# Three score banks, paired context products and the experts' weighted sum on GpSimd, in a fused macaron block

## Chip, cores and metric

One core of a Trainium2 chip runs the whole program in one launch. The metric is the device time of one execution in microseconds, the median of several runs. Engines: TensorE (PE; its weight loads are PEld), VectorE (DVE), ScalarE (ACT), GpSimd (POOL), SyncE (SP, here the DMA queue).

## What is computed

A macaron transformer block on x of shape (8, 512, 128), float32: half a mixture of experts, attention, half the same mixture again.

```python
x = x + 0.5 * ffn(layernorm(x))
x = x + attn(layernorm(x))          # 16 heads of 8, bias on q, k, v, o
x = x + 0.5 * ffn(layernorm(x))
# ffn(x): logits = x @ Wg; top 2 of 8 experts, softmax over the two = combine
#   sum_e combine_e * (relu(x @ W1_e + b1_e) @ W2_e + b2_e) + relu(x @ Ws1 + bs1) @ Ws2 + bs2
# attn(x): softmax(q @ k.T / sqrt(8)) @ v @ Wo + bo, per batch entry of 512 tokens
```

## The kernel before

Each engine has its own stream of instructions, written by hand, and semaphores between them. The program runs through shared experts and routing, 23 blocks of 512 sorted rows of the routed experts (to about 305 us), the attention (to about 865 us) and the second mixture. The experts' results lie in DRAM as rows in token order, two for each token; `sp_pick` (L863) loads them, 512 KB for each batch entry, into `picked`, and `dve_combine` (L759) adds them to X, each row times its gate, in eight 128x128 instructions, one each odd step below 16.

The attention is a software pipeline in rounds t = -2 to 9, one for each of the 8 batch entries and a lead-in and a tail; rounds 2 to 5 are a hardware loop of two rounds. A round has 64 steps: four groups g of four heads, four tiles of 128 tokens, four heads r. In step s of round t:

- TensorE computes `scores_t` (L934), keys by queries, for entry t. ScalarE turns it into `probs` by an exponential (`prob`, L1026). The row maxima are in the product already, as extra rows of q and k.
- TensorE computes `scores` (L923), queries by keys, 32 steps ahead. Only VectorE's maximum reads it (`maxima`, L1089).
- Once in four steps TensorE multiplies four heads' probs with v (`context`, L946), four matmuls of 32 columns that run beside each other in four column groups and add up over the four key tiles in one bank.
- The dictionary MISC places the small products of other entries at fixed steps (logits at 2, turned context at 10, 26, 43, 58, o at 18, v at 28, q at 35, k at 46, counts at 50, maxima's transposes at 6, 22, 39, 54), all through one bank. VectorE adds statistics and norm of entry t+2, and of entry t-1 for the second mixture, and top-2 and row numbers of entry t-2.

The eight PSUM banks are 2 for `scores_t`, 4 for `scores`, one for the context, one for MISC. The scores are handed over in pairs: the semaphore rises at each second one and VectorE takes the maxima of 1024 columns in one instruction; TensorE may write a pair when the pair two before has been read. `scores_t` of step s waits for the exponential of step s-2. `probs` is a ring of 8 tiles.

GpSimd in a round: rstd and bias of entry t+2 after VectorE's statistics (L470, L472, L1192), rstd of entry t-1, and at the end eight scatters (L772) and a copy (L1199) of entry t-2. SyncE issues the DMAs that stack q, k and maxima, and one pick.

The lines of `scores`, of the pair and of the waits:

```python
for j in {0: (s - 1,), 1: (), 2: (s - 2,), 3: (s - 2, s - 1)}[s % 4]:
    ahead, of = entry_ahead(t, j)
    if exists(ahead, BATCH):
        scores(ahead, of)
if s == 1 and exists(t - 1, BATCH):
    context(t - 1, 1 - par, G * QT - 1)
if s % R == 1 and s > R and exists(t, BATCH):
    context(t, par, s // R - 1)
```

Of the kernel before, what the change touches and what calls it, by code (L numbers as in the profile page):

```python
# [23 lines left out]
ALU = mybir.AluOpType  # L24
# [3 lines left out]
P = 128  # L28
# [26 lines left out]
def macaron(nc, x_in, Wq, bq, Wk, bk, Wv, bv, Wo, bo, Wg, W1, b1, W2, b2, Ws1, bs1, Ws2, bs2, out):  # L55
# [39 lines left out]
    with ctx:  # L95
# [77 lines left out]
        xnT = sb("xnT", [P, SEQ])  # L173
        RING = 8
        probs = sb("probs", [P, RING, SEQ])
        ctx_raw = sb("ctx_raw", [P, SEQ]); rden = sb("rden", [P, QT, R])
# [16 lines left out]
        for f in range(2):  # L193
# [4 lines left out]
            for kind, group in (("shared", sh), ("expert", ex)):  # L198
                s = sems(f"{kind}{f}", "h_ps relu h_hi h_lo h_used yT rows_ps rows")
                if kind == "expert":  # L200
# [5 lines left out]
                         "nmaxT_ps nmaxT turn_ps turned ctxT_ps ctxT o_ps added v_ps v xT_ps xT q_ps q k_ps k "  # L206
                         "qk_z qk_hi")
        kept = sem("kept")
# [662 lines left out]
        FIRST_ROUND, ROUNDS = -2, BATCH + 2  # L871
        ST_BANK, S_BANK, CTX_BANK, MISC_BANK = 0, 2, 6, 7
        STEPS = G * QT * R
# [38 lines left out]
        def heads(ap, r, rows):  # L912
            return ap[RP * r:RP * r + rows]

        def pe_attention(pe):
            def scores(b, j):

                g, qt, r = j // (QT * R), j // R % QT, j % R
                if j % (QT * R) == 0:
                    pe.wait_ge(stack_in[g % 2], 16 * (R + 2) * (G // 2 * b + g // 2 + 1))  # L920
                if j % 2 == 0:
                    wait(pe, at["s_read"], STEPS // 2 * b + j // 2 - 1)
                mm = pe.matmul(bank[:, S_BANK + j % 4, :], q_st[:, g, qt * P:(qt + 1) * P], k_st[:, g, r, :],  # L923
                               start=True, stop=True)
                if j % 2:
                    mm.then_inc(at["s_ps"], 1)

            def scores_t(b, s):

                g, kt, r = s // (QT * R), s // R % QT, s % R  # L930
                if s % (QT * R) == 0:
                    pe.wait_ge(nmax_in[g % 2], 16 * (G // 2 * b + g // 2 + 1))
                wait(pe, at["probs"], STEPS * b + s - 1)
                pe.matmul(bank[:, ST_BANK + s % 2, :], k_st[:, g, r, kt * P:(kt + 1) * P],  # L934
                          q_st[:, g, :], start=True, stop=True).then_inc(at["st_ps"], 1)

            def context(b, par, q):

                g, kt = q // QT, q % QT
                pe.wait_ge(at["probs"], STEPS * b + R * (q + 1))  # L940
                if q == 0:
                    pe.wait_ge(at["v"], b + 1)
                if kt == 0:
                    wait(pe, at["ctx_raw"], G * b + g)
                for r in range(R):
                    mm = pe.matmul(heads(bank, r, RP)[:, CTX_BANK, :], v_st[:, par, kt, g * R + r, :],  # L946
                                   probs[:, (R * q + r) % RING, :], start=kt == 0, stop=kt == QT - 1)
                mm.then_inc(at["pv_ps"], 1)
# [48 lines left out]
            def round_(t, par, half):  # L997
                for s in range(STEPS):
                    if exists(t, BATCH):
                        scores_t(t, s)  # L1000


                    for j in {0: (s - 1,), 1: (), 2: (s - 2,), 3: (s - 2, s - 1)}[s % 4]:
                        ahead, of = entry_ahead(t, j)
                        if exists(ahead, BATCH):
                            scores(ahead, of)
                    if s == 1 and exists(t - 1, BATCH):
                        context(t - 1, 1 - par, G * QT - 1)
                    if s % R == 1 and s > R and exists(t, BATCH):
                        context(t, par, s // R - 1)  # L1010
                    if s in MISC and present(t, *MISC[s]):
                        misc(t, par, s)
# [9 lines left out]
        def act_attention(act):  # L1022
            def prob(b, s):
                act.wait_ge(at["st_ps"], STEPS * b + s + 1)
                wait(act, at["pv_ps"], G * QT * b + s // R - 1)
                act.activation(probs[:, s % RING, :], bank[:, ST_BANK + s % 2, :], ACT.Exp).then_inc(at["probs"], 1)  # L1026

# [37 lines left out]
            def round_(t, par, half):  # L1065
                for s in range(STEPS):
                    if s == 4 and exists(t - 1, BATCH):
                        context_out(t - 1, G - 1)
                    if s % (QT * R) == 4 and s > QT * R and exists(t, BATCH):
                        context_out(t, s // (QT * R) - 1)  # L1070
                    if exists(t, BATCH):
                        prob(t, s)

# [9 lines left out]
        def dve_attention(dve):  # L1083
            def maxima(b, j):

                g, qt, r = j // (QT * R), j // R % QT, j % R
                dve.wait_ge(at["s_ps"], STEPS // 2 * b + j // 2 + 1)
                slot2 = S_BANK + j % 4 - 1
                dve.tensor_reduce(nmax[:, g % 2, r - 1:r + 1, qt], bank[:, slot2:slot2 + 2, :],  # L1089
                                  AX.X, ALU.max, negate=True).then_inc(at["s_read"], 1)  # L1090

            def max_parts(b, g):

                n = G * b + g
                hi, lo = nmax_parts[:, g % 2, :, 0, :], nmax_parts[:, g % 2, :, 1, :]
                dve.wait_ge(at["s_read"], 2 * QT * (n + 1))
                wait(dve, at["nmaxT_ps"], n - 1)
# [46 lines left out]
            def round_(t, par, half):  # L1144
                for s in range(STEPS):
                    if exists(t + 2, BATCH):
                        if s % 2 and s < 4 * QT:
                            dve_combine(dve, rt[0], t + 2, par, half + 1, s // 2)
                        if 4 * QT < s <= 5 * QT:
                            dve_stats(dve, at, t + 2, par, s - 4 * QT - 1)  # L1150
                        if s == 5 * QT + 1:
# [15 lines left out]
                    if exists(t - 2, BATCH):  # L1167
                        if s in TOP_AT:
                            dve_top(dve, rt[1], t - 2, None, xr[:, par, :, :], TOP_AT.index(s) + 1)
                        if s in PLACE_AT:  # L1170
                            dve_place(dve, rt[1], t - 2, None, PLACE_AT.index(s) + 1)
                    if s % 4 in (0, 3):
                        j = s - 1 if s % 4 == 0 else s - 2
                        ahead, of = entry_ahead(t, j)
                        if exists(ahead, BATCH):
                            maxima(ahead, of)
                            if of % (QT * R) == QT * R - 1:
                                max_parts(ahead, of // (QT * R))
                    if s in MISC and MISC[s][0] not in ("ctxT", "v", "xT") and present(t, *MISC[s]):
# [4 lines left out]
        def pool_attention(pool):  # L1184
            pool.sem_inc(kept, 1)
            for t in range(FIRST_ROUND, ROUNDS):
                if t + 2 < BATCH:
                    pool_rstd(pool, at, t + 2, t % 2)

                    x = X[:, QT * (t + 2):QT * (t + 3), :]  # L1190
                    pool.wait_ge(at["xn"], QT * (t + 3))
# [9 lines left out]
        def sp_attention(sp):  # L1201
            def stack(b, par, g):
# [10 lines left out]
                elif g >= 2:  # L1213
                    sp.wait_ge(at["s_ps"], QT * R // 2 * (g - 2) + 1)
                sp.dma_start(q_st[0:MAX_ROW, g, :].bitcast(F32),
# [192 lines left out]
```

## Time and profile before

| | us |
|---|---|
| median of 3 runs (1119.91 to 1120.90) | 1120.41 |
| the profiled execution | 1123.19 |
| its span, first to last instruction | 1121.4 |
| attention, first pick to last exponential | about 309 to 860 |
| mean granted TensorE clock | 0.932 |

The profile is one execution on the chip. "Busy" of an engine counts the time that its instructions cover; matmuls are drawn with modelled ends and overlap. What the sequencers do (waits, registers) is not busy. An idle time is put down to the instruction whose semaphore ended it. Clock 1.00 is 2.4 GHz of TensorE, 0.50 is 1.2 GHz.

### The profile page before, as it was taken

How to read it: one execution, taken by the hardware profiler on the slowest of the kernel's cores; microseconds unless marked ns; L12 is line 12 of the kernel's file. 1: busy time of each engine (PE TensorE's matmuls, PEld its weight loads, DVE VectorE, ACT ScalarE, POOL GpSimd, SP SyncE). 2: the span in 40 equal slices, each digit the busy share in tenths (PEclk: the TensorE clock that was granted, in tenths of full speed). 3: DMA queues.
4: the chain of work that ended last, by engine and by line, in shares of the span. 5: the costliest groups of instructions: out<-in, count | busy, mean ns of one | idle time of the engine just before them, and what ended most of it. 6: DMA issues, size and time to landing. Idle time of an engine off the chain costs nothing. (4 is left out here: it accounts for less than half of the span.)

```text
span 1121.4 us, 19017 instructions
## 1 busy us (share of the span) xinstructions
PE 959.7 (86%) x4864; PEld 622.4 (55%) x4864; DVE 850.1 (76%) x1941; ACT 706.3 (63%) x1232; POOL 440.6 (39%) x443
## 2 busy tenths in 40 slices
PE   2789599999327899999999899999997579999986
PEld 2667377777213444455454545555543467777764
DVE  5867589999236778788787778878872569999868
ACT  0456478888211566666666566667665368888884
POOL 2777348888710000101302013130303616888840
PEclk9989789999756999999999899999999689999998
DMA  6113434454123213131413113131100344555325
GB/s 178 49 46 128 119 104 150 151 157 145 45 69 106 80 35 110 35 96 33 129 35 102 46 35 114 32 110 34 54 3 20 112 121 137 152 161 162 105 84 172
DMA packets 86883, 105.33 MB, mean 94 GB/s; under 512 B 14552, under 2 KB 52568, under 8 KB 86808
## 3 DMA queue, kind: packets, MB, share of 16 engines
q1 hardware_dynamic: 76824, 83.90, 25.2%
q0 software_dynamic: 9984, 20.60, 5.4%
q8 instruction: 27, 0.44, 0.2%
q14 instruction: 48, 0.39, 0.1%
HBM read 62.41 MB, written 41.45 MB: 93 GB/s over the span
## 5 line engine op out<-in xcount | busy, mean ns | idle before, releaser
L1026 ACT ACTIVATE sb_probs<-banks 128x512 f32<-128x512 f32 x512 | 289.3, 598 | 166.0 <-PE banks L934 156.4
L1089 DVE TENSOR_REDUCE sb_nmax<-banks 128x2 f32<-128x1024 f32 x256 | 305.5, 1218 | 28.6 <-PE banks L923 23.2
L934 PE MATMUL banks<-sb_xb,sb_xT 128*128 128x512 f32 x512 | 235.4, 462 | 8.3 <-ACT sb_probs L1026 6.9
L795 POOL DMA_INDIRECT expert_rows<-sb_y_rows,sb_result_i x184 | 196.8, 1070 | 50.3 <-issue 49.9
L923 PE MATMUL banks<-sb_xT,sb_xb 128*128 128x512 f32 x512 | 197.8, 426 | 20.5 <-DVE sb_nmax L1089 19.5
L706 DVE TENSOR_TENSOR sb_h_lo<-banks,sb_h_hi 128x512 fp32r<-128x512 f32 x248 | 165.4, 686 | 44.9 <-ACT sb_h_hi L409 44.2
L934 PEld LDWEIGHTS banks<-sb_xb,sb_xT 128*128 128x128 f32 x512 | 97.0, 190 | 154.5 <-ACT sb_probs L1026 137.3
L409 ACT ACTIVATE sb_h_hi<-banks 128x512 fp32r<-128x512 f32 x248 | 148.7, 599 | 13.7 <-PE banks L296 1.8
L470 POOL TENSOR_SCALAR sb_vare<-sb_mv 128x4 f32<-128x4 f32 x24 | 5.6, 232 | 354.6 <-DVE sb_mv L463 354.4
L946 PE MATMUL banks<-sb_probs,sb_v_st 128*32 128x512 f32 x1024 | 137.1, 607 | 6.1 <-ACT sb_ctx_raw L1031 3.9
L403 ACT ACTIVATE banks<-banks,sb_b_col 128x512 f32<-128x512 f32 x184 | 122.5, 666 | 30.7 <-PE banks L296 19.6
L923 PEld LDWEIGHTS banks<-sb_xT,sb_xb 128*128 128x128 f32 x512 | 100.4, 198 | 56.4 <-DVE sb_nmax L1089 35.6
L772 POOL DMA_INDIRECT sorted_rows<-sb_y_rows,sb_row_i x64 | 62.4, 976 | 97.6 <-DVE sb_row_i L541 80.4
L294 PE MATMUL banks<-sb_xb,sb_w_hi 128*128 128x512 f32 x184 | 85.7, 466 | 11.0 <-DVE sb_w_lo L690 5.5
L786 POOL TENSOR_TENSOR sb_w_lo<-sb_w_raw,sb_w_hi 128x512 fp32r<-128x512 f32 x46 | 59.8, 1300 | 57.8 <-DVE sb_w_hi L696 57.1
L295 PE MATMUL banks<-sb_xb,sb_w_hi 128*128 128x512 f32 x184 | 74.5, 405 | 0.0
L296 PE MATMUL banks<-sb_xb,sb_w_lo 128*128 128x512 f32 x184 | 74.1, 403 | 0.0
L772 POOL DMA_INDIRECT sorted_rows<-sb_xn,sb_row_i x64 | 62.8, 982 | 27.8 <-issue 17.9
L294 PE MATMUL banks<-sb_h_hi,sb_w_hi 128*128 128x512 f32 x184 | 73.2, 398 | 0.1
L296 PE MATMUL banks<-sb_h_hi,sb_w_lo 128*128 128x512 f32 x184 | 73.0, 397 | 0.0
L295 PE MATMUL banks<-sb_h_lo,sb_w_hi 128*128 128x512 f32 x184 | 72.3, 393 | 0.0
L403 ACT ACTIVATE banks<-banks,sb_bs_col 128x512 f32<-128x512 f32 x64 | 42.4, 662 | 25.4 <-PE banks L296 24.6
(169 smaller groups left out, 1536.9 us busy)
## 6 DMA issues: line engine op xcount, KB each, us to landing
sb_w_raw<-in_L_ffn_W_dram SPq DMA_DIRECT2D x92, 256.0 KB
sb_x_rows<-sorted_rows SPq DMA_DIRECT2D x46, 260.0 KB
sb_picked<-expert_rows SPq DMA_DIRECT2D x16, 512.0 KB, 4.7
sb_xb<-q_stacks SPq DMA_DIRECT2D x32, 192.0 KB
sb_xT<-k_stacks SPq DMA_DIRECT2D x128, 48.0 KB
sorted_rows<-sb_no_tokens SPq DMA_DIRECT2D x16, 260.0 KB, 2.5
q_stacks<-sb_qk_hi SPq DMA_DIRECT2D x14, 256.0 KB
k_stacks<-sb_qk_hi SPq DMA_DIRECT2D x14, 256.0 KB
```

Of the source, the lines that this page charges most:

```text
L294: pe.matmul(o, wh, xh, start=first, stop=False)
L295: pe.matmul(o, wh, xl, start=False, stop=False)
L296: return pe.matmul(o, wl, xh, start=False, stop=last)
L403: act.activation(bank[:, H_BANK + c, :], bank[:, H_BANK + c, :], ACT.Relu, bias=bias)\
L409: act.activation(h_hi[:, c, :], bank[:, H_BANK + c, :], ACT.Copy).then_inc(s["h_hi"], 1)
L706: dve.tensor_tensor(h_lo[:, c, :], bank[:, H_BANK + c, :], h_hi[:, c, :].bitcast(F32), ALU.subtract)\
L795: pool.indirect_dma_start(ys, bass.IndirectOffsetOnAxis(ap=result_i[:, par, j:j + 1], axis=0), y_rows[:, par, j, 0:D], None).then_inc(s["s ...
L923: mm = pe.matmul(bank[:, S_BANK + j % 4, :], q_st[:, g, qt * P:(qt + 1) * P], k_st[:, g, r, :], start=True, stop=True)
L934: pe.matmul(bank[:, ST_BANK + s % 2, :], k_st[:, g, r, kt * P:(kt + 1) * P], q_st[:, g, :], start=True, stop=True).then_inc(at["st_ps"], 1)
L946: mm = pe.matmul(heads(bank, r, RP)[:, CTX_BANK, :], v_st[:, par, kt, g * R + r, :], probs[:, (R * q + r) % RING, :], start=kt == 0, stop= ...
L1026: act.activation(probs[:, s % RING, :], bank[:, ST_BANK + s % 2, :], ACT.Exp).then_inc(at["probs"], 1)
L1089: dve.tensor_reduce(nmax[:, g % 2, r - 1:r + 1, qt], bank[:, slot2:slot2 + 2, :], AX.X, ALU.max, negate=True).then_inc(at["s_read"], 1)
```

## The change

1. Three banks for `scores_t` and three for `scores`. Each product has its own semaphore step; VectorE takes a maximum of 512 columns for every step, and TensorE may write when the product three before has been read. Step s issues `scores_t` and then `scores` of the same step. 64 steps are no multiple of three, so the bank follows step and parity of the round.
2. `context` is issued for two key tiles in a row, at each step with s % 8 = 2, and `probs` is a ring of 16 tiles: 10 of its own, and 6 that lie in the experts' weight and result buffers, free at that time. ScalarE copies the finished context at step 3 of 16 instead of 4.
3. The weighted sum leaves VectorE. GpSimd multiplies the picked rows by their gates in one 128x1024 instruction and adds them to X in two of 128x512, at the start of its part of the round; VectorE's statistics at step 17 wait for it. In the second mixture `dve_combine` stays.

```diff
@@ -171,8 +171,9 @@
-        RING = 8
-        probs = sb("probs", [P, RING, SEQ])
+        RING = 16
+        probs = sb("probs", [P, 10, SEQ])
@@ -869,7 +870,7 @@
-        ST_BANK, S_BANK, CTX_BANK, MISC_BANK = 0, 2, 6, 7
+        ST_BANK, S_BANK, CTX_BANK, MISC_BANK = 0, 3, 6, 7
@@ -912,26 +913,35 @@
         def heads(ap, r, rows):
...
+        def ring(s):
+            i = s % RING
+            return probs[:, i, :] if i < 10 else (w1_raw, w2_raw, yT)[(i - 10) // 2][:, i % 2, :]
+        def third(par, j):
+            return (j + par) % 3
+        def freed(par, b, j):
+            return STEPS * b + j - (1 if par == 0 and j < 2 else 2)
         def pe_attention(pe):
-            def scores(b, j):
+            def scores(b, par, j):
...
-                if j % 2 == 0:
-                    wait(pe, at["s_read"], STEPS // 2 * b + j // 2 - 1)
-                mm = pe.matmul(bank[:, S_BANK + j % 4, :], q_st[:, g, qt * P:(qt + 1) * P], k_st[:, g, r, :],
-                               start=True, stop=True)
-                if j % 2:
-                    mm.then_inc(at["s_ps"], 1)
-            def scores_t(b, s):
+                wait(pe, at["s_read"], freed(par, b, j))
+                pe.matmul(bank[:, S_BANK + third(par, j), :], q_st[:, g, qt * P:(qt + 1) * P], k_st[:, g, r, :],
+                          start=True, stop=True).then_inc(at["s_ps"], 1)
+            def scores_t(b, par, s):
...
-                wait(pe, at["probs"], STEPS * b + s - 1)
-                pe.matmul(bank[:, ST_BANK + s % 2, :], k_st[:, g, r, kt * P:(kt + 1) * P],
+                wait(pe, at["probs"], freed(par, b, s))
+                pe.matmul(bank[:, ST_BANK + third(par, s), :], k_st[:, g, r, kt * P:(kt + 1) * P],
@@ -944,7 +954,7 @@
-                                   probs[:, (R * q + r) % RING, :], start=kt == 0, stop=kt == QT - 1)
+                                   ring(R * q + r), start=kt == 0, stop=kt == QT - 1)
@@ -997,17 +1007,16 @@
             def round_(t, par, half):
...
-                        scores_t(t, s)
-                    for j in {0: (s - 1,), 1: (), 2: (s - 2,), 3: (s - 2, s - 1)}[s % 4]:
-                        ahead, of = entry_ahead(t, j)
-                        if exists(ahead, BATCH):
-                            scores(ahead, of)
-                    if s == 1 and exists(t - 1, BATCH):
-                        context(t - 1, 1 - par, G * QT - 1)
-                    if s % R == 1 and s > R and exists(t, BATCH):
-                        context(t, par, s // R - 1)
+                        scores_t(t, par, s)
+                    ahead, of = entry_ahead(t, s)
+                    if exists(ahead, BATCH):
+                        scores(ahead, par if s + 2 * QT * R < STEPS else 1 - par, of)
+                    if s % (2 * R) == 2:
+                        b, q, of_par = (t, s // R, par) if s > 2 else (t - 1, G * QT, 1 - par)
+                        if exists(b, BATCH):
+                            context(b, of_par, q - 2)
+                            context(b, of_par, q - 1)
@@ -1020,10 +1029,10 @@
         def act_attention(act):
-            def prob(b, s):
+            def prob(b, par, s):
...
-                wait(act, at["pv_ps"], G * QT * b + s // R - 1)
-                act.activation(probs[:, s % RING, :], bank[:, ST_BANK + s % 2, :], ACT.Exp).then_inc(at["probs"], 1)
+                wait(act, at["pv_ps"], G * QT * b + (s - RING) // R + 1)
+                act.activation(ring(s), bank[:, ST_BANK + third(par, s), :], ACT.Exp).then_inc(at["probs"], 1)
@@ -1064,12 +1073,12 @@
             def round_(t, par, half):
...
-                    if s == 4 and exists(t - 1, BATCH):
+                    if s == 3 and exists(t - 1, BATCH):
...
-                    if s % (QT * R) == 4 and s > QT * R and exists(t, BATCH):
+                    if s % (QT * R) == 3 and s > QT * R and exists(t, BATCH):
...
-                        prob(t, s)
+                        prob(t, par, s)
@@ -1081,19 +1090,18 @@
         def dve_attention(dve):
-            def maxima(b, j):
+            def maxima(b, par, j):
...
-                dve.wait_ge(at["s_ps"], STEPS // 2 * b + j // 2 + 1)
-                slot2 = S_BANK + j % 4 - 1
-                dve.tensor_reduce(nmax[:, g % 2, r - 1:r + 1, qt], bank[:, slot2:slot2 + 2, :],
+                dve.wait_ge(at["s_ps"], STEPS * b + j + 1)
+                dve.tensor_reduce(nmax[:, g % 2, r:r + 1, qt], bank[:, S_BANK + third(par, j):S_BANK + third(par, j) + 1, :],
...
             def max_parts(b, g):
...
-                dve.wait_ge(at["s_read"], 2 * QT * (n + 1))
+                dve.wait_ge(at["s_read"], QT * R * (n + 1))
@@ -1144,9 +1152,9 @@
             def round_(t, par, half):
...
-                        if s % 2 and s < 4 * QT:
-                            dve_combine(dve, rt[0], t + 2, par, half + 1, s // 2)
...
+                            if s == 4 * QT + 1:
+                                dve.wait_ge(rt[0]["combined"], 2 * QT * (t + 3))
@@ -1169,13 +1177,11 @@
-                    if s % 4 in (0, 3):
-                        j = s - 1 if s % 4 == 0 else s - 2
-                        ahead, of = entry_ahead(t, j)
-                        if exists(ahead, BATCH):
-                            maxima(ahead, of)
-                            if of % (QT * R) == QT * R - 1:
-                                max_parts(ahead, of // (QT * R))
+                    ahead, of = entry_ahead(t, s)
+                    if exists(ahead, BATCH):
+                        maxima(ahead, par if s + 2 * QT * R < STEPS else 1 - par, of)
+                        if of % (QT * R) == QT * R - 1:
+                            max_parts(ahead, of // (QT * R))
@@ -1185,9 +1191,18 @@
+                    b, rows = t + 2, picked[:, t % 2, :, :, :]
+                    x = X[:, QT * b:QT * (b + 1), :]
+                    gates = gate[:, :, QT * b:QT * (b + 1)].rearrange("p e q -> p q e")
+                    pool.wait_ge(rt[0]["picked"][b % 2], 16 * (b // 2 + 1))
+                    pool.tensor_tensor(rows, rows, gates.unsqueeze(3).to_broadcast([P, QT, 2, D]), ALU.mult)\
+                        .then_inc(at["weighed"], 1)
+                    pool.wait_ge(at["weighed"], 2 * b + 1)
+                    pool.tensor_tensor(x, x, rows[:, :, 0, :], ALU.add).then_inc(at["weighed"], 1)
+                    pool.wait_ge(at["weighed"], 2 * b + 2)
+                    pool.tensor_tensor(x, x, rows[:, :, 1, :], ALU.add).then_inc(rt[0]["combined"], 2 * QT)
...
-                    x = X[:, QT * (t + 2):QT * (t + 3), :]
@@ -1211,7 +1226,7 @@
-                    sp.wait_ge(at["s_ps"], QT * R // 2 * (g - 2) + 1)
+                    sp.wait_ge(at["s_ps"], QT * R * (g - 2) + 1)
```

TensorE's stream in the attention, from a context product on (L923 and L935 are `scores`, L934 and L944 `scores_t`, L946 and L956 `context`, L973 and L983 the turn). Before:

```order
L946 MATMUL banks<-sb_probs,sb_v_st 32x512 x4
L934 MATMUL banks<-sb_xb,sb_xT 128x512
L923 MATMUL banks<-sb_xT,sb_xb 128x512
L973 MATMUL banks<-sb_ident,sb_ctx_raw 128x128 x4
L934 MATMUL banks<-sb_xb,sb_xT 128x512
L923 MATMUL banks<-sb_xT,sb_xb 128x512 x2
L934 MATMUL banks<-sb_xb,sb_xT 128x512
L923 MATMUL banks<-sb_xT,sb_xb 128x512
L934 MATMUL banks<-sb_xb,sb_xT 128x512
L946 MATMUL banks<-sb_probs,sb_v_st 32x512 x4
```

And now, at a step with a pair and a turn:

```order
L935 MATMUL banks<-sb_xT,sb_xb 128x512
L956 MATMUL banks<-sb_probs,sb_v_st 32x512 x8
L983 MATMUL banks<-sb_ident,sb_ctx_raw 128x128 x4
L944 MATMUL banks<-sb_xb,sb_xT 128x512
L935 MATMUL banks<-sb_xT,sb_xb 128x512
L944 MATMUL banks<-sb_xb,sb_xT 128x512
L935 MATMUL banks<-sb_xT,sb_xb 128x512
```

The two products of four matmuls have become one run of eight, scores and scores_t alternate without a gap, and the turn stands right behind the pair.

GpSimd's stream over one round, after the copy of the round before. Before:

```order
L1199 COPY sb_xn<-sb_y_rows 128x520
L470 TENSOR_SCALAR sb_vare<-sb_mv 128x4
L472 TENSOR_TENSOR sb_rstd<-sb_vare,sb_neg_half 128x4
L1192 TENSOR_TENSOR sb_X<-sb_X,sb_bo_rows 128x512
L470 TENSOR_SCALAR sb_vare<-sb_mv 128x4
L472 TENSOR_TENSOR sb_rstd<-sb_vare,sb_neg_half 128x4
L772 DMA sorted_rows<-sb_y_rows,sb_row_i 40448x130 x8
```

And now:

```order
L1214 COPY sb_xn<-sb_y_rows 128x520
L1198 TENSOR_TENSOR sb_picked<-sb_picked,sb_gate 128x1024
L1201 TENSOR_TENSOR sb_X<-sb_X,sb_picked 128x512
L1203 TENSOR_TENSOR sb_X<-sb_X,sb_picked 128x512
L471 TENSOR_SCALAR sb_vare<-sb_mv 128x4
L473 TENSOR_TENSOR sb_rstd<-sb_vare,sb_neg_half 128x4
L1207 TENSOR_TENSOR sb_X<-sb_X,sb_bo_rows 128x512
L471 TENSOR_SCALAR sb_vare<-sb_mv 128x4
L473 TENSOR_TENSOR sb_rstd<-sb_vare,sb_neg_half 128x4
L773 DMA sorted_rows<-sb_y_rows,sb_row_i 40448x130 x8
```

Three instructions stand between the copy of one round and the variance of the next.

## Rows read from the trace of the kernel before

**Rows 1.** The page, busy time of each engine over the whole program
```profile
PE 959.7 (86%) x4864; PEld 622.4 (55%) x4864; DVE 850.1 (76%) x1941; ACT 706.3 (63%) x1232; POOL 440.6 (39%) x443
```
**Rows 2.** Busy time in 551 to 613 us, then granted clock, DMA share, GB/s
```profile
551.00:613.00 62.00, 59.16 (x331) 31.30 (x330) 51.78 (x112) 40.65 (x74) 11.26 (x13) 1.00 0.23 68
```
**Rows 3.** Groups of VectorE in 551 to 613 us | busy us, mean ns | idle before
```profile
L1089 DVE TENSOR_REDUCE sb_nmax<-banks 128x2 f32<-128x1024 f32 x32 | 38.3, 1217 | 1.8 <-PE banks L923 1.5 <-issue 0.2
L759 DVE SCALAR_TENSOR_TENSOR sb_X<-sb_picked,sb_gate,sb_X 128x128 f32 x8 | 2.8, 346 | 2.2 <-DMA sb_picked<-expert_rows 2.2
```
**Rows 4.** Waits of VectorE in 551 to 613 us: total, times, longest
```profile
DVE sb_qk_lo L1141 <- ACT sb_qk_hi L1063: 4.3, 2, 2.2
DVE sb_X L759 <- DMA sb_picked<-expert_rows: 2.2, 1, 2.2
DVE sb_nmax L1089 <- PE banks L923: 1.5, 3, 0.8
...
DVE sb_rden L1126 <- PE banks L973: 1.0, 2, 0.6
```
**Rows 5.** Timeline (start, length), ScalarE's bias on q, first and fourth round
```profile
400.08 0.66 ACT L1051 ACTIVATE banks<-banks,sb_bqs_col 128x512 f32<-128x512 f32 x1 [0.70 <-PE banks L994]
...
586.56 0.66 ACT L1051 ACTIVATE banks<-banks,sb_bqs_col 128x512 f32<-128x512 f32 x1 [0.70 <-PE banks L994]
```
**Rows 6.** Timeline of TensorE around one context product and one turn
```profile
575.05 0.40 PE L934 MATMUL banks<-sb_xb,sb_xT 128*128 128x512 f32 x1
575.38 1.06 PE L946 MATMUL banks<-sb_probs,sb_v_st 128*32 128x512 f32 x8
576.37 0.50 PE L934 MATMUL banks<-sb_xb,sb_xT 128*128 128x512 f32 x1
576.71 0.39 PE L923 MATMUL banks<-sb_xT,sb_xb 128*128 128x512 f32 x1
...
577.29 0.48 PE L934 MATMUL banks<-sb_xb,sb_xT 128*128 128x512 f32 x1
```
**Rows 7.** Timeline, two scores and the maximum that waits for the first
```profile
593.66 0.63 PE L923 MATMUL banks<-sb_xT,sb_xb 128*128 128x512 f32 x2
...
594.10 1.23 DVE L1089 TENSOR_REDUCE sb_nmax<-banks 128x2 f32<-128x1024 f32 x1 [0.42 <-PE banks L923]
```
**Rows 8.** Timeline of TensorE, the scores before and after the logits
```profile
552.82 0.39 PE L923 MATMUL banks<-sb_xT,sb_xb 128*128 128x512 f32 x1
...
554.30 0.48 PE L934 MATMUL banks<-sb_xb,sb_xT 128*128 128x512 f32 x1
```
**Rows 9.** Timeline of VectorE, pairs of instructions in a row
```profile
603.89 2.36 DVE L1089 TENSOR_REDUCE sb_nmax<-banks 128x2 f32<-128x1024 f32 x2
...
204.68 1.27 DVE L706 TENSOR_TENSOR sb_h_lo<-banks,sb_h_hi 128x512 fp32r<-128x512 f32 x2
```
**Rows 10.** Timeline, GpSimd's copy, VectorE's statistics, GpSimd's addition of the bias
```profile
558.66 0.62 POOL L1199 COPY sb_xn<-sb_y_rows 128x520 f32<-128x520 f32 x1 [2.64 <-DMA sorted_rows<-sb_y_rows,sb_row_i]
...
570.04 0.30 DVE L453 BATCH_NORM_STATS2 sb_bn<-sb_X 128x6 f32 x1
...
581.27 1.28 POOL L1192 TENSOR_TENSOR sb_X<-sb_X,sb_bo_rows 128x512 f32<-128x512 f32 x1 [5.34 <-DVE sb_x_rows L478]
```
**Rows 11.** Timeline of two engines in the expert stage; the cast's min/median/max
```profile
201.35 1.30 POOL L786 TENSOR_TENSOR sb_w_lo<-sb_w_raw,sb_w_hi 128x512 fp32r<-128x512 f32 x1
...
202.07 1.10 DVE L669 CAST sb_w_hi<-sb_w_raw 128x512 fp32r<-128x512 f32 x1
...
L669 DVE CAST sb_w_hi<-sb_w_raw x46: 618/1038/5953, 121.8 to 1053.3; 128x512 fp32r<-128x512 f32 x46
```
**Rows 12.** Timeline, the weighted sum of the first batch entry
```profile
312.58 2.19 DVE L759 SCALAR_TENSOR_TENSOR sb_X<-sb_picked,sb_gate,sb_X 128x128 f32<-128x128 f32 x8 [13.17 <-DMA sb_picked<-expert_rows]
```
**Rows 13.** Timeline of TensorE, context products in the last half round
```profile
840.38 1.06 PE L946 MATMUL banks<-sb_probs,sb_v_st 128*32 128x512 f32 x8
...
843.48 1.06 PE L946 MATMUL banks<-sb_probs,sb_v_st 128*32 128x512 f32 x8
```

More of the change, by code:

```diff
@@ L206, in macaron @@
                          "nmaxT_ps nmaxT turn_ps turned ctxT_ps ctxT o_ps added v_ps v xT_ps xT q_ps q k_ps k "
-                         "qk_z qk_hi")
+                         "qk_z qk_hi weighed")
         kept = sem("kept")
```

## The prediction

> **What bounds the kernel now.** Read in this order: the page's busy times, the busy times of one stretch in the attention, that stretch's groups and waits, and last the timeline of single steps.
>
> The page shows TensorE busy 86% of the span and VectorE 76% [rows 1]. All that the change touches runs between 309 and 860 us. One full round of the attention is the unit: the start of the step for q comes again every (586.56 − 400.08)/3 = 62.2 us [rows 5]. In a stretch of 62 us TensorE is busy 59.2, VectorE 51.8, ScalarE 40.7, at a granted clock of 1.00, the 2.4 GHz level [rows 2]. "Busy" flatters TensorE, since its matmuls overlap: two scores start 0.235 us apart although each is drawn 0.4 long. So look at VectorE. Its 51.8 us hold 32 maxima of 1.217 and 8 weighted sums of 0.346 [rows 3]; of its 10.2 idle us, 4.3 go to ScalarE's part of q and k, 2.2 to the picked rows' DMA, 1.5 to score matmuls and 1.0 to a transpose [rows 4]. VectorE and TensorE hold each other: neither has a free round in hand, and what counts is VectorE's work plus its waits.
>
> **The pieces, from rows.** On TensorE a context product of four matmuls takes from 575.38 to 576.37 = 0.99 us; the gap before it is 0.33, that between the two scores behind it 0.34, not 0.235; four transposes delay the next scores by 577.29 − 576.71 − 0.235 = 0.35 and cost about 0.43 with the longer gap behind them [rows 6]. A maximum starts 0.44 us after the start of its matmul [rows 7]. The logits cost 554.30 − 552.82 − 0.235 = 1.24 [rows 8].
>
> **Part 1, maxima one by one.** Two back-to-back maxima of 1024 columns take 2.36, so in a row one costs 2.36 − 1.22 = 1.14. There is no 128x512 maximum in the trace. Low bound: two 128x512 operations of VectorE from PSUM take 1.27 together at 0.69 each, so 0.585 apart. High bound: the 0.69 itself, as if nothing overlapped [rows 9]. I take 0.60, near the lower one since the new maxima also follow each other. 64 x 0.60 − 32 x 1.14 = +1.9 us of VectorE a round (bounds +1.0 and +7.7).
>
> **Part 2, weighted sum to GpSimd.** VectorE loses 8 x 0.346 = 2.8 busy, some 2.3 net of overlap, and the 2.2 us wait for the DMA. GpSimd has no such product in the trace; its 128x512 addition takes 1.28 [rows 10], so product (1024 columns) and two additions cost 2.55 + 2 x 1.28 = 5.1. The cover: GpSimd ends its scatter and copy at 559.3, so it would be ready at 564.4, and VectorE's statistics, which now wait for the sum, start at 570.0 [rows 10]: 5.6 us of slack, so no stall in full rounds. Behind the three instructions queue only rstd and bias, which wait for those same statistics; SyncE's next pick into the same buffer waits for a sum of two rounds ago, long done. If the sum were late, the maxima from step 17 on would stand behind VectorE's new wait, and TensorE three scores later.
> Another price: operations on SBUF alone can stand in each other's way. A VectorE cast that began at 202.07, while GpSimd was subtracting until 202.65, took 1.10; the shortest of its kind took 0.618 [rows 11]. The new GpSimd work spans about steps 9 to 14, where VectorE has small SBUF operations at steps 12 and 14. Bounds: nothing, and all 5.1 a round. I take 0.6, half of one 1.28, for the one that most probably meets it: 6 x 0.6 = +3.6.
> The Trainium skill (page "SBUF — State Buffer", section "SBUF: two separate sides") says that VectorE in a two-port mode or with two SBUF inputs and GpSimd lock one port pair for a whole instruction, the other waiting until it ends. By that rule each collision costs up to the whole GpSimd instruction; it is rival C.
>
> **Part 3, pairs of context products against three banks.** TensorE now does two products in a row, once in 8 steps: 2 x 0.99 less one switch = 1.88 (bounds 1.75 and 1.98). Follow VectorE from the moment at which it frees the bank of the last scores before the pair. Scores +0.05, gap 0.33, pair 1.88, scores_t and scores 0.34, start of the maximum 0.44: it gets new data after 3.0 us and has three maxima, 1.8. So 1.2 us of nothing, eight times a round, 9.6; with it the small work of TensorE that stands behind five or six of the pairs (logits 1.24, three turns 1.3, and by estimate o 0.8 and counts 0.35) 3.7 more. About 7 of these 13.3 are filled by VectorE's other work that now falls there (statistics, norms, turned context, residual), which leaves 6.3. Before, singles of 0.99 against four banks left only the 1.5 [rows 4].
> What goes: the 2.2 for the DMA. The wait at k is halved, to 0.9, since VectorE comes to it later than TensorE; that at q stays at 1.9, since q stands right behind a pair (step 35) and the chain product, bias, exponential, copy is as long as before. Waits: 6.3 + 0.9 + 1.9 = 9.1. Work: 51.8 + 1.9 − 2.3 = 51.4, 51.6 with something for 32 more waits at the queue's head. Round: 60.7 against 62.2, −1.5. TensorE alone would need 8 x 5.8 + 8.4 = 54.8 (5.8: 16 scores, one pair, two longer gaps; 8.4: the logits, six groups of four transposes at 0.43, and an estimated 4.6 for q, k, v, o, counts and the maxima's own transposes), so it is not the bound. Six rounds have the whole of it: −9.0.
> The third bank for scores_t and the longer ring cost nothing: ScalarE is busy 40.7 of 62 [rows 2].
>
> **Ends.** Before the first round the sum stands on the path to q: VectorE did it in 2.19 [rows 12], GpSimd needs 5.1: +2.9. In the last half round there are no scores, a group of four steps takes 843.48 − 840.38 = 3.10 [rows 13]; a pair and 8 single scores with 0.56 per exponential close in 5.5, so 4 x −0.7 = −2.8. The last pair itself is late by +0.9. The round before it and everything outside the attention: 0.
>
> **Sum.** +2.9 − 9.0 + 3.6 − 2.8 + 0.9 = −4.4, so 1118.8 against the profiled 1123.2. The median of the runs shown is 1120.4, 2.8 lower: **1116.0 us**. About 0.2% (2.2 us) is what a measurement can tell from no change, so this is barely faster.
>
> **Rivals.**
> A, the forecast: VectorE stays the bound and trades one wait for another. Own range 1108 to 1122, chance 0.43.
> B, slower: the pair outlasts the three banks. For it: 3.0 against 1.8 us. Against it: VectorE has some 7 us of other work a round to put there. If only half of that falls in the gaps, +3.5 a round over 6.5 rounds = +23, less −4.4: 1139; at a maximum of 0.64 instead of 0.60 it is +2.6 a round, 1133. It decides from 1.5 us a round of unfilled gaps more than I have: 1126 and up. Chance 0.25.
> C, slower: the port. VectorE waits behind product and additions for 2 us instead of 0.6: 1116 + 6 x 1.4 = 1124; at the full 5.1 it is 1143. Chance 0.12. The rule cited above is the reason to give it a chance of its own.
> D, faster: bigger buffers unlock TensorE. For it: 54.8 is possible, the DMA wait had stopped TensorE too. Then rounds of 58: 1116 − 6 x 2.7 = 1100. Against: VectorE's 51.6 leave only 6.4 for all waits. Chance 0.17.
> E, nothing: DMA wait and weighted sum were hidden anyhow and the maxima cost the same, 1120. Chance 0.03.
>
> **From cases to numbers.** Likeliest 1116. D reaches below 1100 in half of its cases, B and C above 1136 in a third of theirs: 1099 to 1136 leaves out 2 in 10. Faster by over 0.2%: D and 0.6 of A, 0.44. Within: 0.3 of A, a part of B and C, E, 0.18. Slower: 0.38.
>
> **What the profile after would show.** Right: the maxima 0.685 us each and 0.6 apart; VectorE's wait for score matmuls grows from 1.5 to some 5 us a round, always behind a pair; no wait for picked rows, and the wait for the combined sum is nil; q's wait still near 2, k's near 1; step for q every 60.7 us. Wrong: maxima 0.65 or more apart (part 1), casts and small products of VectorE at steps 12 to 15 longer than in the trace before (part 2, C), more than 6 us behind pairs (B), or rounds of 58 (D). A round above 62.2 makes the whole prediction wrong.

## The result, and the profile after

The change takes 1116.6 us (median of 19 executions) where the kernel before takes 1121.7 beside it: ratio 0.9951, interval 0.9937 to 0.9966. The profiled span is 1114.0 against 1121.4. So the change is 0.5% faster, and the interval leaves no change outside. The forecast was 1116.0 in a range from 1099 to 1136, but what follows shows that it was reached by other steps than those written down.

Page of after, busy times (answers to [rows 1]):
```profile
PE 949.7 (85%) x4864; PEld 624.5 (56%) x4864; DVE 844.4 (76%) x2133; ACT 695.1 (62%) x1232; POOL 475.8 (43%) x467
```
One full round of after, from one bias on q to the next (519.00 to 582.50; columns as in [rows 2]), its groups on VectorE and GpSimd (as [rows 3]), and VectorE's waits (as [rows 4]):
```profile
519.00:582.50 63.50, 59.61 (x335) 32.87 (x334) 52.05 (x136) 40.63 (x76) 16.68 (x17) 1.00 0.26 73
```
```profile
L1097 DVE TENSOR_REDUCE sb_nmax<-banks 128x1 f32<-128x512 f32 x64 | 41.4, 677 | 2.4 <-PE banks L935 2.4
L1198 POOL TENSOR_TENSOR sb_picked<-sb_picked,sb_gate 128x1024 f32<-128x1024 f32 x1 | 1.9, 1905 | 0.0
L1203 POOL TENSOR_TENSOR sb_X<-sb_X,sb_picked 128x512 f32<-128x512 f32 x1 | 1.3, 1291 | 0.1
L1201 POOL TENSOR_TENSOR sb_X<-sb_X,sb_picked 128x512 f32<-128x512 f32 x1 | 1.3, 1271 | 0.1
```
```profile
DVE sb_rden L1134 <- PE banks L983: 2.9, 3, 1.2
DVE sb_qk_lo L1149 <- ACT sb_qk_hi L1072: 2.8, 2, 1.9
DVE sb_nmax L1097 <- PE banks L935: 2.4, 4, 0.9
DVE sb_logits L495 <- PE banks L238: 1.7, 1, 1.7
DVE sb_X L1144 <- PE banks L991: 1.0, 1, 1.0
DVE sb_row L528 <- PE banks L248: 0.3, 1, 0.3
```
In these waits `rden` is the turned context, `qk_lo` the low part of q and k, `nmax` a maximum of scores, `logits` the routing logits, `X` the output projection that is added to X, `row` the counts, and `w_hi` (below) the low part of the turned X for the second mixture.

The same round of before, from q to q (523.20 to 586.50), and its waits:
```profile
523.20:586.50 63.30, 60.46 (x336) 32.06 (x335) 52.12 (x113) 41.90 (x76) 12.24 (x14) 1.00 0.25 73
```
```profile
DVE sb_qk_lo L1141 <- ACT sb_qk_hi L1063: 4.3, 2, 2.2
DVE sb_X L759 <- DMA sb_picked<-expert_rows: 2.2, 1, 2.2
DVE sb_nmax L1089 <- PE banks L923: 1.8, 4, 0.8
DVE sb_w_hi L1109 <- ACT sb_w_hi L1048: 1.3, 1, 1.3
DVE sb_rden L1126 <- PE banks L973: 1.0, 2, 0.6
DVE sb_X L1136 <- PE banks L981: 0.2, 1, 0.2
```
Read work and waits together: before 52.12 + 10.8, after 52.05 + 11.1. The wait for the picked rows (2.2) is gone, so is the one for `w_hi` (1.3), and that for q and k is 1.5 shorter. What stands behind a pair (turns, logits, projection, counts, some maxima) waits 5.3 longer. **A full round gained nothing.**

One pair with its surroundings in after, TensorE and VectorE (as [rows 6, 7]):
```profile
587.76 0.49 PE L935 MATMUL banks<-sb_xT,sb_xb 128*128 128x512 f32 x1
588.19 1.92 PE L956 MATMUL banks<-sb_probs,sb_v_st 128*32 128x512 f32 x16
590.04 0.50 PE L944 MATMUL banks<-sb_xb,sb_xT 128*128 128x512 f32 x1
590.38 0.39 PE L935 MATMUL banks<-sb_xT,sb_xb 128*128 128x512 f32 x1
```
```profile
588.42 0.36 DVE L464 BATCH_NORM_AGGREGATE sb_mv<-sb_bn 128x2 f32<-128x6 f32 x4
588.71 1.24 DVE L1097 TENSOR_REDUCE sb_nmax<-banks 128x1 f32<-128x512 f32 x2
590.81 0.69 DVE L1097 TENSOR_REDUCE sb_nmax<-banks 128x1 f32<-128x512 f32 x1 [0.86 <-PE banks L935]
```
From one score to the next past a pair are 2.62 us (587.76 to 590.38). VectorE has two filled banks and four small operations (0.36 together) in hand, and stops for 0.86.

Where the 7.4 us come from by which the two profiled spans differ (the medians differ by 5.1), by the starts of ScalarE's bias on q:

| from q to q | before | after | difference |
|---|---|---|---|
| span's start to first | 323.11 | 325.42 | +2.3 |
| first to second | 17.6 | 18.4 | +0.8 |
| second to third (lead-in) | 59.4 | 53.1 | −6.3 |
| next (lightest round) | 61.0 | 59.5 | −1.5 |
| next two | 62.1, 63.3 | 62.6, 63.6 | +0.7 |
| round with the loop's jump back | 70.3 | 67.8 | −2.5 |
| last | 62.8 | 64.0 | +1.2 |
| from the last q to the end | 401.8 | 399.7 | −2.1 |

Among the stretches from q to q, that with the jump back is the one in which TensorE's clock differs. Before it first, after it second (columns as in [rows 2]):
```profile
586.56:656.82 70.26, 63.32 (x335) 34.58 (x334) 52.71 (x113) 42.04 (x76) 12.26 (x14) 0.93 0.21 66
582.55:650.32 67.77, 60.62 (x335) 33.95 (x334) 51.97 (x136) 40.79 (x76) 16.73 (x17) 0.97 0.24 68
```
For the same 335 matmuls TensorE is drawn busy for 2.7 us less, at a granted clock of 0.97 against 0.93; in the full rounds above, both at 1.00, the difference is 0.85. So a part of these −2.5 is clock, and what changed it stays open.

### The profile page after: what moved, and what is told of

It reads as the page before. It is cut to its first block and busy times, and to the rows that moved or that the text cites. A ratio compares the mean times of both kernels' runs of the same rounds, so it can differ in the third digit from the quotient of the medians.

```text
span 1114.0 us, 19272 instructions
## 1 busy us (share of the span) xinstructions
PE 949.7 (85%) x4864; PEld 624.5 (56%) x4864; DVE 844.4 (76%) x2133; ACT 695.1 (62%) x1232; POOL 475.8 (43%) x467
## 5 line engine op out<-in xcount | busy, mean ns | idle before, releaser
L1097 DVE TENSOR_REDUCE sb_nmax<-banks 128x1 f32<-128x512 f32 x512 | 327.2, 677 | 30.9 <-PE banks L935 24.4
L935 PE MATMUL banks<-sb_xT,sb_xb 128*128 128x512 f32 x512 | 226.5, 451 | 33.6 <-DVE sb_nmax L1097 27.2
L944 PE MATMUL banks<-sb_xb,sb_xT 128*128 128x512 f32 x512 | 221.1, 435 | 1.7 <-ACT sb_yT L1035 0.7
L1035 ACT ACTIVATE sb_probs<-banks 128x512 f32<-128x512 f32 x320 | 172.3, 612 | 40.6 <-PE banks L944 35.9
L935 PEld LDWEIGHTS banks<-sb_xT,sb_xb 128*128 128x128 f32 x512 | 99.8, 195 | 112.5 <-DVE sb_nmax L1097 93.8
L944 PEld LDWEIGHTS banks<-sb_xb,sb_xT 128*128 128x128 f32 x512 | 96.9, 190 | 47.1 <-issue 18.5
L1035 ACT ACTIVATE sb_w_raw<-banks 128x512 f32<-128x512 f32 x128 | 71.7, 599 | 81.5 <-PE banks L944 81.4
L295 PE MATMUL banks<-sb_xb,sb_w_hi 128*128 128x512 f32 x184 | 86.1, 468 | 10.8 <-DVE sb_w_lo L691 4.9
L956 PE MATMUL banks<-sb_probs,sb_v_st 128*32 128x512 f32 x640 | 95.2, 600 | 0.0
```

The costliest lines, as they stand in the source:

```text
L295: pe.matmul(o, wh, xh, start=first, stop=False)
L935: pe.matmul(bank[:, S_BANK + third(par, j), :], q_st[:, g, qt * P:(qt + 1) * P], k_st[:, g, r, :], start=True, stop=True).then_inc(at["s_p ...
L944: pe.matmul(bank[:, ST_BANK + third(par, s), :], k_st[:, g, r, kt * P:(kt + 1) * P], q_st[:, g, :], start=True, stop=True).then_inc(at["st ...
L1035: act.activation(ring(s), bank[:, ST_BANK + third(par, s), :], ACT.Exp).then_inc(at["probs"], 1)
L1097: dve.tensor_reduce(nmax[:, g % 2, r:r + 1, qt], bank[:, S_BANK + third(par, j):S_BANK + third(par, j) + 1, :], AX.X, ALU.max, negate=True ...
```

## Experiments

**The three parts in all combinations.** After = banks in threes (B), pairs with a ring of 16 (P), weighted sum on GpSimd (W). Without B the banks go back to two for `scores_t` and four for `scores`, handed over in pairs, with maxima of two banks; the context products and ScalarE's copy then stand at the steps of the kernel before. Without P a single product stands in every fourth step:
```
-                    if s % (2 * R) == 2:
+                    if s % R == 2:
                         b, q, of_par = (t, s // R, par) if s > 2 else (t - 1, G * QT, 1 - par)
                         if exists(b, BATCH):
-                            context(b, of_par, q - 2)
                             context(b, of_par, q - 1)
-        RING = 16
+        RING = 8
```
without W VectorE weighs again:
```
+                        if s % 2 and s < 4 * QT:
+                            dve_combine(dve, rt[0], t + 2, par, half + 1, s // 2)
...
-                                dve.wait_ge(rt[0]["combined"], 2 * QT * (t + 3))
...
-                    pool.tensor_tensor(rows, rows, gates.unsqueeze(3).to_broadcast([P, QT, 2, D]), ALU.mult)\
...
-                    pool.tensor_tensor(x, x, rows[:, :, 0, :], ALU.add).then_inc(at["weighed"], 1)
...
-                    pool.tensor_tensor(x, x, rows[:, :, 1, :], ALU.add).then_inc(rt[0]["combined"], 2 * QT)
```
Expected, W alone, B alone, P alone:

> The kernel before with the weighted sum on GpSimd alone (4+2 banks, single context products, ring of 8). Theory W (the gain of the change comes from the weighted sum: 2.3 us of VectorE's work and 2.2 to 3.5 us of its wait for the picked rows leave each round, the start pays 2.7): some 3 us less a round over 6 rounds, less the start, ratio to before 0.985 to 0.990, and this kernel is faster than the full change. Rival B (the banks and pairs made the gain): ratio 0.998 to 1.002.

> Three banks and maxima of 512 columns alone; context products stay single, now at each step with s % 4 = 2. Theory W: VectorE's work grows by 1.9 us a round and its waits stay, so 8 x 1.9 = 15 us slower at most, ratio 1.005 to 1.013. Rival B: TensorE is held less by both readers, ratio 0.990 to 0.997.

> Paired context products and the ring of 16 alone, with 4+2 banks, the pair at each step with s % 8 = 1. Two scores_t banks hold 1.2 us of exponentials and two pairs of scores 2.3 us of maxima against a pair of 1.85. Theory W: ScalarE starves but has slack, TensorE saves 0.2 a pair, VectorE waits 0.5 more behind a pair: ratio 0.998 to 1.005. Rival B: faster, 0.990 to 0.996, since fewer switches of the array free TensorE.

Expected, B with P, B with W, P with W:

> The full change without the weighted sum on GpSimd: VectorE keeps the eight sums and the wait for the picked rows. Theory W: slower than the kernel before, ratio 1.004 to 1.012 (1.9 us of maxima and the pair's waits a round, nothing given back but the last half round's 3 us). Rival B: 0.993 to 0.998, since the gain is in the banks.

> The full change with single context products (s % 4 = 2) and a ring of 8. Theory P (pairs behind three banks cost VectorE some 6 us of waits a round): each single of 0.99 is covered by three maxima of 1.8, so waits fall by 3 to 5 us a round, and ratio to before is 0.975 to 0.985, against 0.995 of the full change. Rival (pairs cost nothing, since their saved switches pay for them): 0.994 to 0.997.

> The full change with the old banks (4+2, maxima of 1024 columns in pairs). Theory W: about as fast as the weighted sum alone, 0.984 to 0.992. Rival B (three banks are what makes pairs bearable): slower than the full change, 0.997 to 1.005.

| kernel | median us | ratio to before | interval |
|---|---|---|---|
| W | 1115.0 | 0.9930 | 0.9908 to 0.9953 |
| B | 1128.4 | 1.0054 | 1.0035 to 1.0073 |
| P | 1144.9 | 1.0216 | 1.0200 to 1.0232 |
| B, P | 1141.6 | 1.0198 | 1.0154 to 1.0242 |
| B, W | 1105.2 | 0.9878 | 0.9837 to 0.9919 |
| P, W | 1137.3 | 1.0173 | 1.0130 to 1.0217 |
| B, P, W (the change) | 1116.6 | 0.9951 | 0.9937 to 0.9966 |

P makes it slower next to any company: +23 alone, +13 beside B, +22 beside W, +11 beside both. W makes it faster in any: −7, −8, and −23 and −25 where B is there. B alone costs 7 and beside W gives 10. So the change is a gain of 17 us, of which the pairs take 11 back.

Set against what was expected, B alone lies in its range, at the lower end. W gained less than expected (0.9930, expected 0.985 to 0.990), and that it is faster than the whole change isn't shown, as the two intervals overlap. B with W missed its range by little (0.9878, expected at most 0.985), B with P was slower than both its ranges. P alone and P with W were missed by far: no range went above 1.005, and they came to 1.0216 and 1.0173. One cost had no price in them. With two banks for `scores_t` the pair also stops TensorE for ScalarE's exponentials, 3.8 us in a full round of P with W (from 519.90, 67.7 us long, granted clock 0.95), where W alone has no such wait (from 518.11, 61.9 long, clock 1.00). How the 22 us divide between this, VectorE's waits and the clock was not taken apart.

VectorE's waits in a full round of B with W:
```profile
DVE sb_qk_lo L1148 <- ACT sb_qk_hi L1071: 4.0, 2, 2.1
DVE sb_nmax L1096 <- PE banks L935: 1.2, 3, 0.7
DVE sb_w_hi L1116 <- ACT sb_w_hi L1056: 1.1, 1, 1.1
DVE sb_logits L495 <- PE banks L238: 0.8, 1, 0.8
DVE sb_rden L1133 <- PE banks L983: 0.5, 2, 0.3
DVE sb_X L1143 <- PE banks L991: 0.4, 1, 0.4
```
The waits behind products are 2.9 (maxima, logits, turns, projection) where the change has 8.3 with the counts; the sum of all waits is 8.0 against 11.1, and the round 61.6 against 63.5.

**Is it the pair or the ring?** B with W, and only `RING = 8` made 16, with its tiles.

> Base: banks plus weighing with single context products, 1105.2 us; only the ring grows from 8 to 16 slots. Theory (the price of pairing is that two context products stand in one step of TensorE): no difference, 1101 to 1109. Rival (the price is the ring: probabilities in three other tiles, ScalarE allowed further ahead): it comes to the time of the whole change, about 1117.

1105.1 us, 0.9847 (0.9834 to 0.9860): the ring costs nothing beside three banks, and the two products in one step cost the 11.

**Do the small products behind the pairs matter?** In the whole change they go two steps on, a turn three, on every engine, since all read this dictionary:
```
-{2: ("logit", ...), 10: ("turn", ...), 18: ("o", ...), 26: ("turn", ...), 50: ("count", ...), 58: ("turn", ...)
+{4: ("logit", ...), 12: ("turn", ...), 20: ("o", ...), 29: ("turn", ...), 52: ("count", ...), 60: ("turn", ...)
```


> Base: the whole change, 1116.6 us; the small TensorE products that share a step with a pair (logits, three turns, output projection, count) go two steps later (one turn three), nothing else. Theory (VectorE waits for what stands behind the pairs: rden 2.9, logits 1.7, X 1.0 us in a full round): those waits fall to under 2 us together, a full round from 63.6 to about 60.5, 1095 to 1104 in all. Rival (the pair holds up the scores themselves, and so the maxima and exponentials, wherever the small products stand): 1113 to 1120, the time of VectorE's wait turns up at the maxima.

1120.2 us, 0.9985 (0.9975 to 0.9996): no gain; against the change, by their medians, 3.6 us slower. The rival holds. VectorE's waits in a full round (517.71 to 581.06, 63.35 us where the change has 63.56):
```profile
DVE sb_nmax L1097 <- PE banks L935: 6.5, 8, 1.2
DVE sb_qk_lo L1149 <- ACT sb_qk_hi L1072: 2.8, 2, 1.9
DVE sb_logits L495 <- PE banks L238: 0.4, 1, 0.4
DVE sb_w_hi L1117 <- ACT sb_w_hi L1057: 0.2, 1, 0.2
DVE sb_rden L1134 <- PE banks L983: 0.2, 1, 0.2
```
Eight waits for scores in place of four, 0.8 each: one per pair. The rows of the change named the instruction that happened to stand first behind a pair. VectorE runs dry at every pair, whatever waits there. In the profiles the rounds of the two kernels are within 0.5 us of each other but for the one with the jump back, 71.4 at a granted clock of 0.93 against the change's 67.8 at 0.97. So it is not shown that the 3.6 us come from the new places of the small products.

**Why do three banks alone lose?** B alone, with the eight weighted sums on VectorE in steps 8 to 15 in place of every other one from 1:
```
-                        if s % 2 and s < 4 * QT:
-                            dve_combine(dve, rt[0], t + 2, par, half + 1, s // 2)
+                        if 2 * QT <= s < 4 * QT:
+                            dve_combine(dve, rt[0], t + 2, par, half + 1, s - 2 * QT)
```


> Base: banks alone, 1128.4 us, the weighted sum on VectorE; its eight operations stand in steps 8 to 15 in place of the odd steps 1 to 15. Theory (banks alone lose because VectorE stops 3.8 us a round for the picked rows, and with one maximum a step nothing runs beside that stop): the wait falls to under 0.5 us, 1128 falls by 15 to 25, to 1103 to 1113. Rival (it is the work of the sum itself on VectorE, 4.2 us a round, that GpSimd takes): 1122 to 1130.

1114.7 us, 0.9931 (0.9912 to 0.9950), 13.7 below B alone: somewhat less than the theory's 15 to 25, outside the rival. The wait for picked rows is gone from its full rounds. Of the 23 us that W gives beside B, 13.7 go with this stop and the other 9.6 (to 1105.2) with the work: over the five rounds from the third q on VectorE is busy 267.4 us here and 257.7 in B with W. In B alone that stop also costs clock. VectorE's wait, and windows of B alone around it (the column before the last two is the granted clock):
```profile
561.59 0.35 DVE L760 SCALAR_TENSOR_TENSOR sb_X<-sb_picked,sb_gate,sb_X 128x128 f32 x1 [3.79 <-DMA sb_picked<-expert_rows]
```
```profile
556.00:560.00 4.00, 3.66 (x25) 2.22 (x25) 1.73 (x5) 2.00 (x4) 3.08 (x4) 1.00 0.98 282
560.00:564.00 4.00, 1.96 (x7) 1.15 (x5) 2.41 (x6) 1.32 (x3) 0.21 (x2) 0.84 0.42 131
564.00:568.00 4.00, 4.00 (x18) 1.75 (x17) 3.50 (x13) 1.91 (x4) 0.47 (x1) 0.73 0.01 4
568.00:572.00 4.00, 3.84 (x22) 1.97 (x20) 3.96 (x18) 2.69 (x7) 0.00 (x0) 1.00 0.02 6
```
VectorE waits 3.79, so TensorE, its banks full, stops for 2.04; then its clock is granted at 0.84 and 0.73 on average, that is, for part of these 8 us at the level of 1.2 GHz, and back at 1.00 from 568.

**Is VectorE's wait for q and k worth anything?** It was the largest single wait left in B with W. The same kernel, and VectorE's subtraction for q and k two steps later in its order:
```
-   if s in MISC and MISC[s][0] not in ("ctxT", "v", "xT") and present(t, *MISC[s]):
+   if s in MISC and MISC[s][0] not in ("ctxT", "v", "xT", "q", "k") and present(t, *MISC[s]):
        misc(t, par, half, s)
+   if s - 2 in MISC and MISC[s - 2][0] in ("q", "k") and present(t, *MISC[s - 2]):
+       misc(t, par, half, s - 2)
```


> Base: banks plus weighing, 1105.2 us; VectorE's subtraction for the low parts of q and k stands two steps later in its order, so that it need not wait for ScalarE's two passes (4.0 us a full round). Theory (VectorE's waits add to the round, since its work of 52.8 and its waits make up the 61.6): a full round falls by 2.5 to 3.5 us, 1080 to 1092 in all. Rival (TensorE, busy 59.6 of 63.5 us, bounds the round): the wait comes back at the maxima, 1101 to 1107. Second rival, slower: the bank of the small products comes free later and TensorE waits for it, 1108 to 1115.

**1085.7 us**, 0.9668 (0.9651 to 0.9684), the fastest kernel here, 19.4 below B with W and 31 below the change. Three rounds, each from q to q, two before the jump and one after it, first of this kernel and then of B with W:
```profile
449.77:508.17 58.40, 58.01 (x321) 31.52 (x320) 51.82 (x131) 40.23 (x77) 8.28 (x8) 1.00 0.23 70
508.17:568.57 60.40, 59.72 (x335) 33.04 (x334) 52.54 (x136) 40.68 (x76) 16.69 (x17) 0.97 0.26 76
632.92:691.84 58.92, 58.25 (x335) 32.11 (x334) 52.84 (x136) 40.35 (x77) 16.70 (x17) 1.00 0.27 77
```
```profile
454.17:515.28 61.11, 58.80 (x321) 31.70 (x320) 51.81 (x131) 40.52 (x77) 8.31 (x8) 1.00 0.23 67
515.28:576.88 61.60, 59.24 (x335) 32.13 (x334) 52.78 (x136) 40.67 (x77) 16.70 (x17) 1.00 0.26 75
644.71:706.31 61.60, 59.24 (x335) 32.12 (x334) 52.78 (x136) 40.69 (x76) 16.74 (x17) 1.00 0.25 74
```
The first and the last give 2.7 us for a wait of 4.0, the middle one only 1.2, at a granted clock of 0.97 where the other five have 1.00. VectorE's work is the same to 0.3, and TensorE is now drawn busy for all but 0.4 to 0.7 of each round. In the last round the wait for scores grew to take the rest, 2.3 where B with W has 1.2:
```profile
DVE sb_nmax L1096 <- PE banks L935: 2.3, 4, 0.7
```
**The same edit on the whole change, and on W alone.**

> Base: the whole change, pairs included; VectorE's subtraction for q and k two steps later in its order, as in the version without pairs, where that took 1105.2 to 1085.7 us. Theory (the price of a pair and VectorE's wait for q and k are separate costs on the same engine, so both show): the pairs still cost their 11 us, 1094 to 1100 in all. Rival (with the wait for q and k gone VectorE has the time to take up what a pair delays): 1084 to 1089. Second rival (the pairs hold the scores, and VectorE's order is not what bounds the round then): 1111 to 1118.

1097.7 us, 0.9795 (0.9767 to 0.9823): the pairs still cost 12.0; the wait for q and k is worth 19.0 with them as without.

> Base: the weighed sum alone on GpSimd, with the banks in twos, 1115.0 us; the same later subtraction. Theory (three banks are worth about 10 us beside the weighed sum, and this stays): 1093 to 1098. Rival (the third bank only let the maxima run on while VectorE waited for q and k): 1083 to 1089, as with three banks. If the later place is of use only with three banks: 1110 to 1116.

1105.5 us, 0.9862 (0.9831 to 0.9892): between the ranges, so none of the three held. The edit gives 9.5 with banks in twos and 19.4 in threes, and the third bank is worth 10 before it and 20 behind it. With twos the waits for scores rise. The round from 518.11 of W alone, then that from 511.16 of this kernel:
```profile
DVE sb_nmax L1100 <- PE banks L936: 2.1, 5, 0.8
DVE sb_nmax L1100 <- PE banks L936: 4.2, 10, 0.8
```
About half of the 4 us that go come back there. That round is only 0.8 shorter (61.9 to 61.1), the one before it 2.3. Why two banks let only half through was not taken further.

## Why the prediction came out as it did

- **"Six rounds have the whole of it: −9.0" failed**, and with it its own test, that "a round above 62.2 makes the whole prediction wrong": three rounds of after take 62.6, 63.6 and 64.0, and the one with the jump 67.8. Two things are wrong in the step. The 62.2 was an average over three rounds (61.0, 62.1, 63.3), the first two of them without some of the work of older batch entries (305 and 321 matmuls against 335); a full round of before takes 63.3. And the waits were put at 9.1; they are 11.1. VectorE's work came out near the forecast (52.05 against 51.6), and the two waits for q and k as forecast (1.9 and 0.9). The sum of waits also left out, without a reason, the 1.3 us that VectorE waits for `w_hi` in a round of before. That did no harm, since they are gone in after.
- **Part 1** held: a maximum is 0.677 long. Two in a row take 1.24 to 1.27, so they start 0.60 apart, as taken.
- **Part 2, the gain:** the DMA wait went, and GpSimd had its slack. Product and additions take 555.05 to 559.74, 4.7 us (forecast 5.1), VectorE's statistics begin at 563.46: 3.7 to spare, not 5.6.
- **Part 2, the collision, +3.6, failed.** In the whole span it cost about 0.5 us. The prediction had taken one collision in each round. This is the one VectorE operation that was lengthened much, and GpSimd's beside it:
```profile
690.87 0.63 DVE L508 TENSOR_TENSOR sb_gap<-sb_top_v 128x4 f32 x1
```
```profile
690.19 1.30 POOL L1203 TENSOR_TENSOR sb_X<-sb_X,sb_picked 128x512 f32<-128x512 f32 x1
```
  It usually takes 0.165 (median of 16) and here ends at 691.50, with GpSimd's addition. A second one took 0.23 (559.54 to 559.77) beside an addition that ended at 559.74. Maxima from PSUM beside GpSimd kept their 0.68. The Trainium skill (page "SBUF — State Buffer", section "SBUF: two separate sides") has a VectorE operation with two SBUF inputs wait for a GpSimd instruction that reads SBUF and started first, until that one ends. These two operations agree with it. Rival C erred in how many would meet, two small ones in the whole attention.
- **Part 3, pairs against three banks**, was of the right kind and too small. Pair 1.85 (forecast 1.88). Waits for scores and for what stands behind pairs are 8.3 against 6.3: the "about 7 of 13.3" that other work should fill was 5. The wait for scores by itself grew to 2.4 and not to "some 5", as the rest is booked on what stands first behind a pair. Undoing the pairs shows 11 us for them, so rival B's mechanism ("more than 6 us behind pairs") was there and was paid for by the other two parts. A full round near rival D's 58 exists too, at 58.9, but only with the pairs undone and VectorE's wait for q and k gone.
- **Outside the full rounds:** the start was +2.3 (+2.9). "The round before it: 0" failed: the stretch from the second to the third q, which holds half of that round and half of the first full one, gained 6.3. In before VectorE waited 3.5 us there for picked rows (at 371.05) and 6.5 for q and k; in after the first wait is gone, the second is 5.3, and its work is 1.1 less. W alone has 4.4 of the 6.3 (396.83 − 341.79 = 55.0). From the last q on −2.1 (forecast −1.9 with the last pair, and half a full round's gain).
- The terms that missed cancel. The five q-to-q intervals after the third q gave −2.05, any collision within them, where −1.5 + 0.6 each made −4.5; of these −2.05, −2.5 are the round with the jump. The stretch before them gave −6.3 where the forecast has some −0.5 (half a full round). The hit to 0.6 us is luck in that sense. That the parts pull against each other the prediction did say, but with sizes that did not come out.

## What to carry to other kernels

Cost each part of a compound change alone and in pairs before it is judged: here one part gave 7 us alone and another cost 7 alone, the two together gave 17, and the third took 11 of these. Where two engines hand banks to each other, read the longest stretch in which the producer makes none (2.6 us here) against what the consumer has in hand (two or three times 0.6), and don't count on small work to fill it: moving that work only changed which instruction waited. Where an engine takes its instructions in order and waits on another's chain (4 us a round for q and k), placing the instruction two steps later costs nothing. It gave 19 us with three banks and 9.5 with the banks in twos, more than the whole change did; on the kernel before by itself it was not run.

## What the hardware showed unexpectedly

A stop of VectorE for a DMA reached the clock of TensorE: in B alone 3.79 us of waiting stopped TensorE for 2.04, and after it the granted clock was 0.84 and 0.73 for 4 us each. Over five rounds from the third q on B alone had a mean of 0.95 and TensorE 307.6 us busy, B with W 0.99 and 295.8, for the same instructions; so a part of the difference between them is clock. How much was not taken apart. In the profile of the eight sums in later steps, where that stop is gone, the round from 515.25 has a clock of 1.00 where B alone has 0.95 from 526.83.
